# Gate and up projections of a gated feed-forward block as seven block products instead of eight

**Profile.** The page is one execution under the profiler, slowest core; times in us unless marked ns, Lnnn a source line. Parts: engine busy times, 40 slices in busy tenths (PEclk is TensorE's granted clock), DMA queues, the critical chain, the costliest instruction groups (busy, mean ns, idle before and its releaser), DMA issues.

```text
span 1973.2 us, 24996 instructions; the slowest of 8 cores (1970.7 to 1973.2 us)
## 1 busy us (share of the span) xinstructions
PE 1916.3 (97%) x10012; PEld 886.0 (45%) x10012; DVE 497.6 (25%) x716; ACT 299.5 (15%) x493; POOL 135.9 (7%) x248
## 2 busy tenths in 40 slices
PE   5679999999999999999999999999999999999999
PEld 5534444444444444444444444444444334444445
DVE  7994605000552111111111111111113330000000
ACT  5752031011001111111111111111112220000000
POOL 4000000000000000000000000000001010010100
PEclk9989999999999999999999999999999999999999
DMA  9930009542965999999999999999989566491940
GB/s 156 158 53 1 1 1 168 118 77 43 218 187 91 96 79 98 102 94 79 100 102 94 76 102 102 91 79 103 102 61 139 76 117 140 95 161 43 152 97 30
DMA packets 87152, 191.49 MB, mean 97 GB/s; under 512 B 24320, under 2 KB 41984, under 8 KB 84352
## 3 DMA queue, kind: packets, MB, share of 16 engines
q0 software_dynamic: 47424, 134.23, 46.7%
q1 hardware_dynamic: 34368, 46.87, 27.9%
q10 hardware_dynamic: 5248, 8.78, 1.7%
HBM read 286.33 MB, written 16.78 MB: 154 GB/s over the span
## 4 chain that ended last, share of the span: by engine, by line
PE 93%; DVE 4%; DMA 2%; issue 1%; POOL 0%; ACT 0%; DVEq 0%; another core or an unknown queue 0%; ACTq 0%; POOLq 0%
PE pp L871 23%; PE pp L857 22%; PE pp L882 20%; PE pp L769 8%; PE pp L798 6%; PE pp L813 6%; PE pp L759 3%; DVE bn L468 3%; PE pp L931 3%; DMA arena<-xT 2%; PE pp L839 1%; PE pp L826 1%; PE pp L690 1%; DVE mx L481 1%; PE pp L667 0%
## 5 line engine op out<-in xcount | busy, mean ns | idle before, releaser
L871 PE MATMUL pp<-arena 128*128 128x512 bf16 x2048 | 463.4, 379 | 0.0
L857 PE MATMUL pp<-arena 128*128 128x512 bf16 x2048 | 462.9, 379 | 0.0
L882 PE MATMUL pp<-arena 128*128 128x512 bf16 x1792 | 392.3, 379 | 0.2 <-DVE arena L595 0.2
L857 PEld LDWEIGHTS pp<-arena 128*128 128x128 bf16 x2048 | 200.3, 98 | 241.7
L871 PEld LDWEIGHTS pp<-arena 128*128 128x128 bf16 x2048 | 197.7, 98 | 247.3 <-issue 13.2
L882 PEld LDWEIGHTS pp<-arena 128*128 128x128 bf16 x1792 | 172.7, 98 | 217.3 <-issue 13.6
L595 DVE TENSOR_TENSOR arena<-arena,pp 128x512 bf16<-128x512 bf16 x128 | 88.1, 688 | 601.3 <-PE pp L871 601.3
L401 ACT ACTIVATE arena<-pp 128x512 bf16<-128x512 f32 x128 | 76.4, 597 | 785.9 <-PE pp L857 785.9
L769 PE MATMUL pp<-arena 128*128 128x512 bf16 x768 | 167.8, 379 | 0.0
L769 PEld LDWEIGHTS pp<-arena 128*128 128x128 bf16 x768 | 74.5, 98 | 91.7 <-issue 3.4
L798 PE MATMUL pp<-arena 128*128 128x512 bf16 x512 | 110.7, 379 | 0.0
(11 more groups left out here) (85 smaller groups left out, 974.5 us busy)
## 6 DMA issues: line engine op xcount, KB each, us to landing
arena<-w1H POOLq DMA_DIRECT2D x64, 512.0 KB, 9.3
arena<-w3H POOLq DMA_DIRECT2D x64, 512.0 KB, 8.4
arena<-w2H POOLq DMA_DIRECT2D x64, 512.0 KB, 7.0
arena<-xT POOLq DMA_DIRECT2D x32, 512.0 KB, 51.6
arena<-arena SPq DMA_DIRECT2D x120, 128.0 KB, 13.1
arena<-wvH POOLq DMA_DIRECT2D x16, 512.0 KB, 5.5
arena<-woH POOLq DMA_DIRECT2D x4, 2048.0 KB, 24.9
arena<-xT SPq DMA_DIRECT2D x8, 1024.0 KB, 6.6
```

The lines of the kernel that those rows point to most:

```text
L857: mm = e.matmul(bank[u % 2], w1_sb[a % 4][:, c, :], y2[:, c, tt * 512:(tt + 1) * 512], start=(c == 0), stop=(c == 15))
L871: mm = e.matmul(bank[2 + u % 2], w3_sb[a % 4][:, c, :], y2[:, c, tt * 512:(tt + 1) * 512], start=(c == 0), stop=(c == 15))
L882: mm = e.matmul(bank[4 * (p % 2) + tc], hp[:, b, (4 * tg + tc) * 128:(4 * tg + tc + 1) * 128], w2_sb[q % 16][:, b % 4, :], start=(b == 0), ...
```

**Starting point.**

- median of 3 runs: 1973.71 us (1973.68 to 1973.91)
- span of the profiled execution, slowest core: 1973.2 us (cores 1970.7 to 1973.2)
- TensorE (PE) busy: 1916.3 us, 97% of the span
- VectorE (DVE) busy: 497.6 us, 25%
- ScalarE (ACT) busy: 299.5 us, 15%
- granted TensorE clock, slowest core: 0.993 of full speed
- chain that ended last: PE 93%, DVE 4%, DMA 2%, issue 1%
- of it, lines 871 and 857 (gate and up): 23% and 22%

**Computes.**

```python
def ffn(x, W1, W2, W3):                 # W1, W3: (8192, 2048); W2: (2048, 8192)
    up_gate = einsum('bsd,hd->bsh', x, W1)
    up_lin = einsum('bsd,hd->bsh', x, W3)
    hidden = silu(up_gate) * up_lin
    hidden = fwht(hidden)               # Walsh-Hadamard transform over the 8192
    return einsum('bsh,dh->bsd', hidden, W2)

x = x + attention(layernorm(x), Wq, Wk, Wv, Wo)   # x: (2, 4096, 2048) float32
x = x + ffn(layernorm(x), W1, W2, W3)
```

**Modification.** The hidden blocks are taken in pairs, m = 0 to 29. For each pair, the 2 x 2 blocks of weights (two hidden blocks by two halves of the input features) times the 2 x 2 blocks of tokens (two halves of features by two halves of tokens) are made by seven products of eight matmuls instead of eight, for w1 and for w3 (Strassen's identity in Winograd's form). The four last hidden blocks keep the old products. VectorE forms four sums of weights per pair and matrix (128x1024, bf16 from SBUF), and once four sums of the tokens in four column pieces; the latter, and the first weight sums, stand in the stage of the output projection. Partial products that several results share accumulate in one PSUM bank; ScalarE copies them to float32 in SBUF between products, and VectorE adds the other bank to the copies, so SiLU and the multiplication read SBUF for three of four results. The Hadamard step is done in two halves per pair, in one pair of banks. Weights come as one load per pair and matrix (1 MB in bf16, twice as large as before) into two buffers each. To make room, the second token half of `hp` is written to DRAM and read back in four loads once the stage has ended. The first half is scattered as before, with rows half as long.

```diff
-UNITS = ([(a + da, tt) for a in range(0, TAIL, 2) for tt in range(2) for da in range(2)]
-         + [(a, tt) for tt in range(2) for a in range(TAIL, NA)])
-UNIT_OF = {at: u for u, at in enumerate(UNITS)}
+NM = TAIL // 2
+TAIL_UNITS = [(a, tt) for tt in range(2) for a in range(TAIL, NA)]
+PRODUCTS = (1, 2, 5, 6, 3, 7, 4)
...
-        y2 = carve(R1, BF16, 16, OWN)
+        y2 = [carve(R1 + 16 * KB * i, BF16, 16, 512) for i in range(2)]
...
-        w1_sb = [carve(R2 + 8 * KB * i, BF16, 16, 128) for i in range(4)]
-        w3_sb = [carve(R2 + 8 * KB * i + 4 * KB, BF16, 16, 128) for i in range(4)]
+        y2s = {k: carve(R2 + 8 * KB * (k - 1), BF16, 8, 512) for k in (1, 2, 3, 4)}
+        w1_sb = [carve(off, BF16, 2, 16, 128) for off in (R3, R0 + 64 * KB)]
+        w3_sb = [carve(off, BF16, 2, 16, 128) for off in (R0 + 104 * KB, R0 + 72 * KB)]
+        w1_sum = {k: carve(R0 + (120 + 2 * i) * KB, BF16, 8, 128) for i, k in enumerate((2, 3, 4))}
+        w3_sum = {k: carve(R0 + (112 + 2 * i) * KB, BF16, 8, 128) for i, k in enumerate((2, 3, 4))}
...
-        sg = [carve(R3 + KB * i, BF16, 512) for i in range(6)]
-        h1s = [carve(R3 + 6 * KB + 2 * KB * i, BF16, OWN) for i in range(2)]
+        sg = [carve(R0 + (86 + i) * KB, BF16, 512) for i in range(8)]
+        gf = {k: carve(R0 + (94 + 2 * i) * KB, F32, 512) for i, k in enumerate((11, 12, 22))}
+        lf = {k: carve(R0 + (80 + 2 * i) * KB, F32, 512) for i, k in enumerate((11, 12, 22))}
+        h1s = [carve(R0 + (100 + 2 * i) * KB, BF16, OWN) for i in range(2)]
...
+        def p_count(m, k):
+            return 7 * m + PRODUCTS.index(k) + 1
+
+        def sg_of(m, rc):
+            return sg[4 * (m % 2) + (11, 21, 12, 22).index(rc)]
...
+            for m in range(NA // 2):
+                if m == 0:
                     e.wait_ge(s_v, 16)
-                if a >= 4:
-                    e.wait_ge(s_g, UNIT_OF[a - 4, 1] + 1)
-                e.dma_start(out=w1_sb[a % 4].rearrange("p c q -> p (c q)"),
-                            in_=w1H[a, :, :]).then_inc(s_w1[a % 4], 16)
-                if a >= 4:
-                    e.wait_ge(s_lm, UNIT_OF[a - 4, 1] + 1)
-                e.dma_start(out=w3_sb[a % 4].rearrange("p c q -> p (c q)"),
-                            in_=w3H[a, :, :]).then_inc(s_w3[a % 4], 16)
+                elif m == 1:
+                    e.wait_ge(s_wom, 32)
+                else:
+                    e.wait_ge(s_gp, p_count(m - 2, 4))
+                e.dma_start(out=w1_sb[m % 2].rearrange("p a c q -> p (a c q)"),
+                            in_=w1H[m, :, :]).then_inc(s_w1[m % 2], 16)
+                if m == 0:
+                    e.wait_ge(s_xst[0], 48)
+                    e.wait_ge(s_y2n, 7)
+                elif m >= 2:
+                    e.wait_ge(s_lp, p_count(m - 2, 4))
+                e.dma_start(out=w3_sb[m % 2].rearrange("p a c q -> p (a c q)"),
+                            in_=w3H[m, :, :]).then_inc(s_w3[m % 2], 16)
...
-            for m in range(30):
+            for m in range(NM):
+                e.wait_ge(s_h1e, 4 * m + 2)
+                for s in range(2):
+                    row = s * 64 + 2 * m
+                    e.dma_start(out=h1_dram[row:row + 2, :, :].rearrange("r p t -> (r p) t"),
+                                in_=h1s[s][:, 512:1024]).then_inc(s_scr, 16)
                 e.wait_ge(s_h1e, 4 * m + 4)
                 for da in range(2):
                     for s in range(2):
                         row = s * 64 + 2 * m + da
-                        e.dma_start(out=hp[row:row + 1, :, :],
-                                    in_=h1s[s][da * 64:(da + 1) * 64, :]).then_inc(s_sc, 16)
-            for tt in range(2):
-                e.wait_ge(s_h1e, 4 * (30 + tt) + 4)
+                        e.dma_start(out=hp[0][row:row + 1, :, :],
+                                    in_=h1s[s][da * 64:(da + 1) * 64, 0:512]).then_inc(s_sc, 16)
...
+            e.wait_ge(s_tl, 8)
             e.wait_ge(s_h, 256)
+            for k in range(4):
+                e.dma_start(out=hp[1][:, 16 * k:16 * (k + 1), :],
+                            in_=h1_dram[:, 16 * k:16 * (k + 1), :]).then_inc(s_hp1[k], 16)
...
+            def g_copy(m, k, rc):
+                if m == 0 and k == 1:
+                    e.wait_ge(s_y2t, 16 * 7)
+                e.wait_ge(s_gp, p_count(m, k))
+                src = bank[2] if k == 5 else bank[0]
+                e.copy(gf[rc], src).then_inc(s_gcp, 1)
+
+            def l_copy(m, k, rc):
+                e.wait_ge(s_lp, p_count(m, k))
+                if m >= 1:
+                    e.wait_ge(s_hid, 4 * (m - 1) + (11, 12, 22).index(rc) + 1)
+                src = bank[5] if k == 5 else bank[3]
+                e.copy(lf[rc], src).then_inc(s_lcp, 1)
+
+            def silu(m, rc):
+                if rc == 21:
+                    e.wait_ge(s_gp, p_count(m, 4))
+                else:
+                    e.wait_ge(s_gf, 3 * m + (11, 12, 22).index(rc) + 1)
+                if m >= 2:
+                    e.wait_ge(s_h, 8 * (m - 1))
+                e.activation(sg_of(m, rc), bank[0] if rc == 21 else gf[rc], AF.Silu).then_inc(s_silu, 1)
+
+            def lo_copy(m, tt):
+                e.wait_ge(s_h, 8 * m + (8 if tt == 0 else 4))
+                e.copy(lo_f[tt], bank[6]).then_inc(s_lo, 1)
...
+            for m in range(NM):
+                g_copy(m, 1, 11)
+                if m == 0:
+                    l_copy(m, 1, 11)
+                silu(m, 11)
+                g_copy(m, 5, 22)
+                g_copy(m, 6, 12)
                 if m >= 1:
...
-                if u == 124:
-                    scatter_upper(0)
+                    lo_copy(m - 1, 1)
+                silu(m, 12)
+                silu(m, 22)
+                if m >= 1:
+                    l_copy(m, 1, 11)
+                    lo_copy(m - 1, 0)
+                    silu(m, 21)
+                    l_copy(m, 5, 22)
+                else:
+                    l_copy(m, 5, 22)
+                    silu(m, 21)
+                l_copy(m, 6, 12)
+            tail_silu(0)
...
+            def y2_sums(t):
+                cols = slice(t * 128, (t + 1) * 128)
+                b11, b21 = y2[0][:, 0:8, cols], y2[0][:, 8:16, cols]
+                b12, b22 = y2[1][:, 0:8, cols], y2[1][:, 8:16, cols]
+                t1, t2, t3, t4 = [y2s[k][:, :, cols] for k in (1, 2, 3, 4)]
+                e.wait_ge(s_y2t, 16 * (5 + t))
+                e.tensor_tensor(t1, b12, b11, ALU.subtract).then_inc(s_y2s, 1)
+                e.wait_ge(s_y2s, 4 * t + 1)
+                e.tensor_tensor(t2, b22, t1, ALU.subtract).then_inc(s_y2s, 1)
+                e.tensor_tensor(t3, b22, b12, ALU.subtract).then_inc(s_y2s, 1)
+                e.wait_ge(s_y2s, 4 * t + 2)
+                e.tensor_tensor(t4, b21, t2, ALU.subtract).then_inc(s_y2s, 1)
+
+            def w_sums(w, sums, s_sum, m):
+                a11, a12 = w[:, 0, 0:8, :], w[:, 0, 8:16, :]
+                a21, a22 = w[:, 1, 0:8, :], w[:, 1, 8:16, :]
+                e.tensor_tensor(sums[3], a11, a21, ALU.subtract).then_inc(s_sum, 1)
+                e.tensor_tensor(a21, a21, a22, ALU.add).then_inc(s_sum, 1)
+                e.wait_ge(s_sum, 4 * m + 2)
+                e.tensor_tensor(sums[2], a21, a11, ALU.subtract).then_inc(s_sum, 1)
+                e.wait_ge(s_sum, 4 * m + 3)
+                e.tensor_tensor(sums[4], a12, sums[2], ALU.subtract).then_inc(s_sum, 1)
+
+            def g_sums(m):
+                e.wait_ge(s_w1[m % 2], 16 * (m // 2 + 1))
+                if m == 0:
+                    e.wait_ge(s_xst[2], 32)
+                else:
+                    e.wait_ge(s_gp, p_count(m - 1, 7))
+                w_sums(w1_sb[m % 2], w1_sum, s_gsum, m)
+
+            def l_sums(m):
+                e.wait_ge(s_w3[m % 2], 16 * (m // 2 + 1))
+                if m == 0:
+                    e.wait_ge(s_xst[1], 48)
+                else:
+                    e.wait_ge(s_lp, p_count(m - 1, 7))
+                w_sums(w3_sb[m % 2], w3_sum, s_lsum, m)
...
+                    if ob == 1 and ic == NI - 1:
+                        g_sums(0)
+                    if ob == 2 and ic >= 5:
+                        y2_sums(ic - 5)
...
+            def g_out(m, k, rc, copy, b):
+                e.wait_ge(s_gp, p_count(m, k))
+                e.wait_ge(s_gcp, 3 * m + copy)
+                e.tensor_tensor(gf[rc], gf[rc], bank[b], ALU.add).then_inc(s_gf, 1)
+
+            def l_out(m, k, rc, copy, b):
+                e.wait_ge(s_lp, p_count(m, k))
+                e.wait_ge(s_lcp, 3 * m + copy)
+                e.tensor_tensor(lf[rc], lf[rc], bank[b], ALU.add).then_inc(s_lf, 1)
+
+            def gated(m, rc):
+                h = sg_of(m, rc)
+                e.wait_ge(s_silu, 4 * m + (11, 12, 22, 21).index(rc) + 1)
+                if rc == 21:
+                    e.wait_ge(s_lp, p_count(m, 4))
+                    e.tensor_tensor(h, h, bank[3], ALU.mult).then_inc(s_hid, 1)
+                else:
```

(275 more changed lines are left out.)

97 lines of the change are left out of this document (49 added, 48 removed).

**Outcome.** The kernel now needs 2.9% less time.

The changed kernel took 1916.09 us (median of 4 runs, 1914.86 to 1916.98) beside 1973.81 us for the kernel before in the same session: a ratio of 0.9707, with a 95% interval of 0.9693 to 0.9721. It is faster by 57.7 us. In some executions the cores of one die ran at a lower granted clock and took longer; the times given here leave those out. The profiled execution of the slowest core spans 1915.1 us. The cores are no longer alike: cores 0, 2, 4 and 6 took 1902 to 1903 us, cores 1, 3, 5 and 7 took 1913 to 1915.

A forecast was written before the change was run, and what follows sets the result against it. The prediction took TensorE to bound the kernel where the change acts: 1973.7 us, less 104 saved over thirty pairs, plus 8 for the start and 4 for small waits, gave 1882; it said 1884 us, between 1870 and 1920.

The forecast's parts named there:

- TensorE bounds the stage, and the saving is two groups of eight of sixteen per pair: In the changed stage, a pair falls from 28.29 to 24.8 us on TensorE; thirty pairs save 104 us.
- VectorE has room: Per pair, VectorE with the added sums is busy 13 to 21 us of 24.8, if each sum comes in time.
- Small waits between products, 4 us: In the chain of copies and sums, half a microsecond a pair, 15 us at most; 4 us taken.
- The start of the stage, estimated at 6 to 9 us of waiting for sums in VectorE's order: First weight sums and token sums stand around the last normalization; TensorE reaches the fifth product 7 us in; 8 us taken.
- The DMAs as the way to a slower end, through the scatter in the steady pairs: If half rows cost as much as whole ones, plus copies to DRAM: pair over 30 us, kernel 2030; slower overall 0.08.
- The shares of the kernel before, 55.8% and 50.0%: Weight and scatter queues' shares of the DMA engines in this stage, 15.8 and 14.1 of 28.29 us; read as a slowdown risk.

**Why the prediction was right in its direction and range, and short by 32 us.**

The main cause of the outcome: a pair of hidden blocks takes fourteen groups of eight matmuls instead of sixteen, 25.07 us instead of 28.29 with TensorE never waiting, which saves 96.6 us over thirty pairs; and 39.7 us of it are lost at the start of the stage, most of them because the transpose of a token block took 39.3 us to land instead of 4.3, beside three weight loads that were issued with it and just behind it. The kernel went from 1973.8 to 1916.1 us; 1884 was forecast, 1870 to 1920 the range. That the time lies inside the range is in part luck: no term of the forecast stood for a slowed transpose, and the wide upper end took in what it cost.

- **TensorE bounds the stage, and the saving is two groups of eight of sixteen per pair.** Right. 104 us were forecast and 96.6 measured: the Hadamard step in two halves takes 2 x 0.34 = 0.68 us where 0.65 was forecast, and 112 matmuls took 24.39 us, 217.8 ns each, where sixteen in a row had taken 3.453 us on average, from the start of one group to that of the next, which is 215.8 ns each. Together that is 25.07 us where 24.8 were forecast.
- **VectorE has room.** Right. 13 to 21 us busy per pair were allowed; in the middle of the stage VectorE was busy 171.7 of 300 us, which is 14.3 of 25.07. The sum of 1024 bf16 elements, bounded at 0.4 to 1.4 us, measured 0.69.
- **Small waits between products, 4 us.** Too much: the profile has none after the first pair. Each copy and sum ended before the product that needed it.
- **The start of the stage, estimated at 6 to 9 us of waiting for sums in VectorE's order.** This is the step that failed: its term measured 39.7 us, of which 37.0 are waits and 2.7 matmuls at the lower clock after the idle stretch. The cost was in the DMAs: the change moved the first load of w3, and both loads of the second pair, from some 100 us before the last transposes to the moment when one of them starts. With the three loads held until the transposes had landed, the transpose took 5.2 us at most, TensorE waited 16.5 us for the held w3 instead, and the kernel took 1897.7 us. In that run the token sum that the fifth product needs was ready at 610.6 us, and four products that started at 599.66 with one wait of 0.8 us would have ended at 607.5; so a start with neither a slowed transpose nor a held load would have cost about 4 us, an estimate from these times. With the token sums moved in VectorE's order and the loads left alone, the transpose still took 39.6 us and the kernel 1915 us. With four loads of the old kernel moved to that moment and nothing else changed, its transpose took up to 20.8 us and the old kernel rose from 1974.0 to 1982.8 us (one run).
- **The DMAs as the way to a slower end, through the scatter in the steady pairs.** It did not come, but the danger was looked for in the wrong stretch. In the steady pairs the queue of the scatter took 8.3% of the DMA engines instead of 50.0%, the loads kept 52.9%, and TensorE waited for neither. The shares of the kernel before, 55.8% and 50.0% and so over 100% together, were no sign of a limit; those of the start, where a 4 us transpose took 39, could not be read from the kernel before, except from its first transpose, which took 17.6 us beside loads that filled 87.5% of the engines.

Sum of what was measured: 1973.2 - 96.6 + 39.7 = 1916.3 us, against 1915.1 us of the profiled span; 1.1 us of the difference lies in front of the stage, which began at 599.54 us on the slowest core of the kernel after and at 600.68 on that of the kernel before.

What stays open: why the transpose and a load slow each other so far, and why with three loads it was 12 us worse on every second core. With the four loads of the old kernel the odd cores were worse too, 19.6 to 20.8 us against 14.9 to 15.4; at the first transpose of the old kernel the even ones were, 17.6 to 18.4 us against 14.3 to 15.6. The Trainium skill, page "DMA: Bandwidth & Descriptors", section "Queues, rings and completion order", states that each DMA engine takes turns between the queues that have work, one packet at a time. In the steady stage 6868 packets moved 49.97 MB, so one load has 144, 9 for each of the 16 engines, at 0.529 x 600 us x 16 / 6868 = 0.74 us a packet. By that rule alone the transpose beside one load would be put off at most by all nine, 9 x 0.74 = 6.7 us, an estimate from the page and these numbers, and land within about 11 us. The trace does not agree: it landed after 23.6 to 27.6 us. That turns are taken may be so; but the load's packets took 4.7 us each beside the transpose, from 585 to 600 us of the changed kernel, and no run here shows why. Loads with rows half as long, in the old kernel, 2 MB in all, held up the transpose less (it landed after 14.9 to 20.8 us) than one load of 1 MB with long rows; whether row length is the reason was not tried alone.

**What to carry to other kernels.**

Fewer matmuls for more sums paid almost in full in this stage, which TensorE bounds and in which VectorE, with the sums, was busy 57% of the time: of 3.45 us per pair on paper, 3.22 arrived. Count the start of the stage by itself: a change that needs room for new tiles moves the first loads, and what they then run beside can matter: here the start, with a DMA transpose on the critical path slowed by such loads, cost two fifths of the gain. When a wait names an engine, follow the chain until a DMA or real work stands there; the wait here named VectorE, and the cause was a load issued on GpSimd's queue.

**What the runs showed of the hardware.**

- A transpose in the DMA engines that lands in 4.3 us alone took 23.6 to 27.6 us beside one casting load of 1 MB and up to 39.3 us beside three. The one load was slowed as well, from 10 to 11.5 us to between 23.4 and 26.8.
- TensorE's granted clock was at half, 1.2 GHz, when it began again after 33 us without work, and 24 matmuls took 8.05 us instead of 5.35.
- The scatter of 64 KB into single partitions lands in 6.2 us where 128 KB took 13.1: half the bytes in the same number of rows took half the time. The queue's share of the engines fell by more, from 50.0% to 8.3%, though it carries the copies to DRAM as well; why was not tried.
